# The expert number of the next tile read behind the staging copies of the present one

**Trace summary.** The page is one execution under the profiler, slowest core; times in us unless marked ns, Lnnn a source line. Parts: engine busy times, 40 slices in busy tenths (PEclk is TensorE's granted clock), DMA queues, the critical chain, the costliest instruction groups (busy, mean ns, idle before and its releaser), DMA issues.

```text
span 312.6 us, 6449 instructions
## 1 busy us (share of the span) xinstructions
PE 263.4 (84%) x1938; PEld 131.0 (42%) x1941; DVE 176.8 (57%) x431; ACT 229.9 (74%) x366; POOL 80.6 (26%) x137
## 2 busy tenths in 40 slices
PE   2589989999989999989999989896689969999940
PEld 2455645222222222222222222225478858998930
DVE  4799975445454545454545454547796625766723
ACT  4449787999999999999999999972687314545510
POOL 8892013101010101010101010503027836544430
PEclk9999999999999999999999999999999998999995
DMA  7999691101010101010101010189801136111015
GB/s 206 361 399 406 251 208 25 40 4 38 4 36 6 35 7 35 7 34 8 34 8 34 8 33 9 32 304 324 114 13 51 45 80 187 34 36 35 27 44 191
DMA packets 29011, 29.31 MB, mean 94 GB/s; under 512 B 15341, under 2 KB 22913, under 8 KB 28864
## 3 DMA queue, kind: packets, MB, share of 16 engines
q1 hardware_dynamic: 27536, 26.21, 27.8%
q0 software_dynamic: 1456, 2.86, 3.0%
HBM read 21.62 MB, written 7.45 MB: 93 GB/s over the span
## 4 chain that ended last, share of the span: by engine, by line
PE 41%; issue 17%; ACT 14%; DVE 13%; POOL 6%; DMA 4%; DVEq 1%; ACTq 1%; POOLq 0%; SPq 0%
PE bank L1388 13%; ACT w2T L1077 10%; PE bank L1370 7%; POOL xs_dram L497 5%; PE bank L1501 4%; PE bank L1238 3%; PE bank L1509 3%; ACT arenaB L1077 3%; PE bank L1200 2%; DVE arenaB L953 1%; PE bank L1264 1%; DMA x_sb<-in_x_dram 1%; PE bank L1148 1%; DMA arenaA<-ys_dram 1%; DVE arenaB L959 1%
## 5 line engine op out<-in xcount | busy, mean ns | idle before, releaser
L763 DVE TENSOR_TENSOR arenaA<-bank,arenaA 128x512 f32<-128x512 f32 x80 | 55.2, 690 | 80.0 <-PE bank L1388 80.0
L1077 ACT ACTIVATE arenaB<-bank 128x1024 f32<-128x1024 f32 x80 | 77.5, 1021 | 2.5 <-PE bank L1370 0.3
L1077 ACT ACTIVATE w2T<-bank 128x1024 f32<-128x1024 f32 x80 | 76.6, 1030 | 3.2 <-PE bank L1370 2.7
L1370 PE MATMUL bank<-qS,keys 64*128 64x512 bf16 x328 | 63.0, 386 | 10.7 <-ACT w2T L1077 7.6
L1370 PEld LDWEIGHTS bank<-qS,keys 64*128 64x128 bf16 x328 | 15.7, 93 | 98.4 <-ACT w2T L1077 51.3
L1110 ACT ACTIVATE mask_u<-bank,arenaB 128x128 f32<-128x128 f32 x92 | 26.1, 368 | 33.3 <-PE bank L1501 33.3
L1388 PE MATMUL bank<-arenaB,vcur 128*32 128x512 f32 x320 | 42.6, 604 | 2.7 <-DVE vcur L756 2.5
L417 POOL CAST keep<-flags 128x1 f32 x12 | 2.2, 187 | 158.8 <-DVE arenaC L655 138.5
L1388 PE MATMUL bank<-w2T,vcur 128*32 128x512 f32 x320 | 42.6, 605 | 0.0
L1501 PE MATMUL bank<-arenaB 128*128 128x128 f32 x184 | 26.7, 292 | 2.4 <-DVE arenaB L945 2.4
L1501 PEld LDWEIGHTS bank<-arenaB 128*128 128x128 f32 x184 | 23.3, 200 | 5.0 <-DVE arenaB L945 4.8
(11 more groups left out here) (320 smaller groups left out, 340.2 us busy)
## 6 DMA issues: line engine op xcount, KB each, us to landing
mask_u<-in_L_ffn_w_dram SPq DMA_DIRECT2D x2, 2048.0 KB, 10.5
mask_u<-in_mask_BxSxS_bk_dram SPq DMA_DIRECT2D x6, 560.5 KB, 12.6
ctx_sb<-in_ctx_dram SPq DMA_DIRECT2D x3, 768.0 KB, 12.7
qS<-qparts_dram SPq DMA_DIRECT2D x4, 448.0 KB
mask_u<-in_mask_BxSxS_bk_dram SPq DMA_DIRECT2D x6, 240.0 KB, 10.8
keys_in<-kparts_dram SPq DMA_DIRECT2D x40, 32.0 KB
mask_u<-in_mask_BxSxS_bk_dram SPq DMA_DIRECT2D x1, 1121.0 KB, 7.2
qparts_dram<-arenaA SPq DMA_DIRECT2D x2, 512.0 KB, 7.7
```

Of the source, the lines that this page charges most:

```text
L763: nc.vector.tensor_tensor(a, bank[:, 4 + k % 2, :], a, ALU.add).then_inc(s["ac"], 1)
L1077: nc.scalar.activation(probs[u % 8], bank[:, 2 * (u % 2):2 * (u % 2) + 2, :].rearrange("p a b -> p (a b)"), ACT.Exp, scale=SCALE).then_inc ...
L1370: last = mm(bank[:, 2 * (u % 2) + a, :], keys[rows, g, :], qS[rows, g, cols], start=not hides, stop=True, tile_position=(64 * a, 0))
```

**Timings so far.**

- time, median of 3 runs: 314.69 us (314.69 to 314.72)
- the profiled execution: 314.32 us, span 312.6 us
- TensorE busy: 263.4 us (84%)
- ScalarE busy: 229.9 us (74%)
- VectorE busy: 176.8 us (57%)
- GpSimd busy: 80.6 us (26%)
- staging copies of w1 (L951): 23, 10.1 us
- staging copies of w2 (L953): 23, 11.9 us
- mean granted TensorE clock: 0.982

**Reference program.**

```python
x = x + xattn(layernorm(x), ctx, ctx, mask, Wq, bq, Wk, bk, Wv, bv, Wo, bo)
x = x + ffn(layernorm(x), gate_w, w1, b1, w2, b2)

def ffn(x, gate_w, w1, b1, w2, b2):
    probs = softmax(einsum('bsd,ed->bse', x, gate_w))
    topk_probs, topk_idx = top_k(probs, 2)
    oh = one_hot(topk_idx, 8)
    h = gelu(einsum('bsd,fed,bske->bskf', x, w1, oh) + take(b1, topk_idx))
    y = einsum('bskf,def,bske->bskd', h, w2, oh) + take(b2, topk_idx)
    return sum(y * topk_probs[..., None], axis=-2)
```

**Modification.** The read of the expert number moves from the head of `stage` to its end, where it fetches the number of the next tile; the number of tile 0 is read once ahead of the first call.

```diff
+            def expert_of(j):
+                return dve.value_load(tile_e_i[0:1, j:j + 1], min_val=0, max_val=E - 1)
+
+            expert = [expert_of(0)]
+
             def stage(j):
-                e = dve.value_load(tile_e_i[0:1, j:j + 1], min_val=0, max_val=E - 1)
+                e = expert[0]
                 if j >= 3:
                     dve.wait_ge(s["yps"], j - 2)
                 nc.vector.tensor_copy(wst[:, j % 3, 0:512], w1T[:, bass.ds(e, 1), :, :].rearrange("p x a f -> p (x a f)"))
                 nc.vector.tensor_copy(wst[:, j % 3, 1024:1024 + FT], b1T[:, bass.ds(e, 1), :].rearrange("p x a -> p (x a)"))
                 nc.vector.tensor_copy(wst[:, j % 3, 512:1024], w2T[:, bass.ds(e, 1), :, :].rearrange("p x a d -> p (x a d)")).then_inc(s["stg"], 1)
+                if j + 1 < NT:
+                    expert[0] = expert_of(j + 1)
```

**Outcome.** New time over old: 0.9905, so faster.

The kernel takes 311.78 us (median of 6, 311.23 to 312.30) where the kernel before took 314.69 us beside it: a ratio of 0.9905, interval 0.989 to 0.992, so some 0.9% faster. In some executions TensorE's granted clock is lower and the time over 1.5% longer; two of these, among the ten of the first experiment, are left out of the ratios. The profiled execution of after has a span of 309.5 us, 3.1 us less than that of before.

The account below looks back on a forecast made before the run. The prediction took the expert-tile loop, TensorE and VectorE nearly level, as the bound: 1.9 us of TensorE waits plus 1.8 us of slower starts, 3.7 us at most, 3.1 us taken, giving 311.6 us, between 310.8 and 313.6.

Parts of the forecast that it names:

- That VectorE and TensorE hold each other up in the loop: Expert-tile loop: the two engines pass a delay once in two tiles; VectorE idles 0.46 us per stage before the first copy.
- That VectorE's queue works ahead: Behind the last staging copy: register work runs ahead of the engine, so a 0.65 us weight copy hides most of it.
- The turn that the prediction named as the strongest against it: Row copy: the moved read delays it 0.2 us more in 8 rounds, 1.6 us, ending at 316.3 us; slower: 0.07.
- That the gain is what TensorE loses by waiting and by slower starts: Loop, TensorE: its waits and late up-projections come back, 3.7 us at most, 3.1 us taken.
- The two terms: TensorE in the loop: 1.9 us of waiting in 8 rounds, and 1.8 us from slower up-projection starts.
- The second: Up-projections in 8 rounds: 1.16 us after a wait against 0.93 us following work, 1.8 us in all.
- That VectorE's round becomes 0.4 us shorter: VectorE's part of the loop's round: some 0.4 us shorter, more than TensorE ever waits.
- That the four early tiles give nothing: Four early tiles: they wait for the transfers of rows, so the change gains nothing there.

Follow-up runs that it names:

- the first experiment: The changed kernel with the next tile's read at the head of the stage, ahead of the present tile's first copy; measured 0.9993 of before (0.9967 to 1.0020).

**Why the prediction was right in its total and wrong in three of its terms.**

**The main cause.** In the loop over the tiles VectorE scales the output of one tile, makes three staging copies for a later one (w1, first bias, w2) and copies that tile's turned rows (the row copy); only then may TensorE start its up-projection. In the kernel before this reached TensorE just too late: from the scaling's start to the start of the up-projection it took 2.06 us (267.26 to 269.32), where TensorE has 1.9 us of other work to do. Moving the read of the expert number behind the copies shortened the part from the start of the scaling to the start of the row copy from 1.73 to 1.07 us, and the tile went from 2.14 to 1.90 us, which is TensorE's own work. The place of the read is the cause: put back at the head, even for the next tile so that no copy there needs it, the kernel took 0.9993 of the time before.

What decides is whether the row copy ends before TensorE's weight load is due, some 1.6 us behind the scaling's start (267.39 to 268.97 us in the changed kernel). One round of each kernel that was run:

| kernel | scaling's start to row copy's end | one tile, mean of 12 |
|---|---|---|
| before, with a second read at the head | 2.42 us | 2.33 us |
| changed, but the next tile's read at the head | 2.01 us | 2.13 us |
| changed, with a second read behind the copies | 2.00 us | 2.19 us |
| before | 2.00 us | 2.14 us |
| before, with GpSimd's write held back | 1.77 us | 2.05 us |
| changed, with an additional copy | 1.54 us | 1.92 us |
| changed | 1.36 us | 1.90 us |

Under 1.6 us a shorter path brings nothing more. What had to be saved was thus some 0.4 us, from 2.00 to 1.6 us, and not the 0.2 us of TensorE's usual wait.

**That VectorE and TensorE hold each other up in the loop, with 0.46 us of issue time per stage ahead of the first copy: right.** That time left the profile, and TensorE's waits for the row copy with it.

**That VectorE's queue works ahead, so the read costs little behind the copies: right for one read, by a small margin.** In the changed kernel the row copy starts 0.41 us behind the last copy's start; in the one stage that reads no further number, the last, it is 0.34 us (292.70 to 293.04). So one read costs 0.07 us there. A second read at the same place cost 0.64 us and took the whole gain away (1.0013 of the time before). The turn that the prediction named as the strongest against it, a read that delays the row copy by more than the gap it leaves, was that near.

**That the gain is what TensorE loses by waiting and by slower starts, 3.7 us at most: right in kind, too small in size.** The loop from first to last scaling gave 4.25 us. The two terms are the right ones. The second was mis-sized: it set the 1.16 us of a late up-projection against 0.93 us, and in the changed kernel one takes 0.89 us, so 8 late ones cost 2.2 us and not 1.8 us, and the sum is 4.1 us. No wait stayed, either, where the prediction had kept 0.6 us back for some. The slower start is also the more stubborn of the two: with GpSimd's write held back in the kernel before, TensorE's waits fell from 1.9 to 0.6 us, yet every second up-projection still took 1.16 us, since its weight load no longer ran ahead, and only about half the gain came (0.9953). The row copy has to be done ahead of TensorE's weight load, not just ahead of its matmul. In the program this is the place of a wait: `up` waits for the row copy ahead of its first instruction, although the weights that it loads come from the staging buffer. No run moved that wait.

**That VectorE's round becomes 0.4 us shorter, which is more than TensorE ever waits: mis-sized, and misread.** The round became 0.66 us shorter up to the row copy, and TensorE's longest wait was 0.5 us. The prediction read the w2 copy of 0.65 us as a given; 0.23 us of it was a wait for GpSimd's instruction, and the earlier start took the copy out of its way, 0.17 us for the row copy. This is not a second cause to be added: 0.19 us of extra copying in the changed kernel cost nothing (311.87 us), while by itself the freed copy gives about half (in the tile 0.09 of 0.24 us). Either step moves the path towards the same threshold; the read's 0.48 us carries it across. That copy stands in for GpSimd's hold by its size; the hold itself was not forced on the changed kernel.

**That the four early tiles give nothing: wrong for the execution profiled.** They cost. Their copies came sooner as well and met GpSimd's scatters (its indirect writes of the rows), which stand on the chain there: 16 of them took 18.28 us instead of 17.66 us, 0.62 us, most of the 0.93 us by which the loop began later. That is how copies and scatters happened to fall rather than a price of the move: with the next tile's read at the head the 16 took 18.28 us, too, and with a second read at the head of the kernel before 17.89 us. Of the rest 0.18 us was there before the first scatter; the tail's 0.22 us was not traced to the change. Where the loop begins also hangs on TensorE's clock just ahead of it: in the seven profiled executions its first scaling came between 261.49 us, with a granted clock of 1.00 between 258 and 264 us, and 264.59 us, with 0.50 (the lower level, 1.2 GHz).

That 311.6 us came out near the measured 311.78 us is luck in part: the loop gave 1.15 us more than the 3.1 us forecast, and the profiled execution lost the same 1.15 us outside it.

On GpSimd and VectorE the Trainium skill, SBUF — State Buffer, section Who interferes with whom, says that VectorE's copies in a two-port mode and GpSimd share one pair of ports, that whoever issues first has it for the whole instruction, and that the other "fully blocks". The traces agree with one waiting for the other, in both directions: w2 copies that end 0.22 to 0.24 us after GpSimd's instruction, scatters of 1.2 us behind a w2 copy. They differ on "whole instruction", if that is the span in the profile: w2 copies that started 0.04 us into GpSimd's 0.96 us ran their 0.42 us unhindered, and those that were held had started 0.53 us or more into it. The measurement decides: here an earlier or later start of half a microsecond chose who waits. In which mode the copies ran, and when within its span GpSimd's instruction used the ports, no view shows.

**What to carry to other kernels.**

A register read on VectorE's queue delayed the copies behind it, whether or not they needed it (the first copy came 0.4 us late with a read for the next tile ahead of it): put such a read where the engine has work of its own to cover it and count how many fit, here one. When two engines hand work to each other, look for how long before its matmul TensorE loads weights; an operand that comes between the two costs time that no wait of the matmuls shows (a tile of 2.13 instead of 1.90 us here). Ask of a saving whether it carries the path across that point: here 0.19 us on its far side was worth nothing. And when copies move in time, look again at what GpSimd does under them, in the stages before and behind as well.

**What the runs showed that was not expected.**

- A read of one number into a register, with its register work, costs VectorE's queue some 0.5 to 0.6 us when nothing hides it: the second read behind the copies moved the row copy by 0.64 us, and a second read at the head of the kernel before widened the gap there from 0.46 to 0.94 us, the mean of 16 stages, 12 of which had 1.02 to 1.05 us.
- With the next tile's read at the head, TensorE's matmuls never waited for the row copy, yet a tile took 2.13 us instead of 1.90 us: the weight load of the up-projection waited 0.16 us and started together with the matmuls, not 0.11 us ahead of them.
- GpSimd's instruction for an indirect write took 0.95 us alone and 1.14 us when w2 copies started 0.29 us into it, as it did in nearly every tile of the changed kernel with an additional copy; there it was GpSimd that gave way.
